# Softmax row sums of a graph attention: from ScalarE's accumulators and GpSimd to two columns of ones in the attention matmuls

## The chip, the cores and the metric

The kernel runs on one core of one Trainium2 chip. A core has five engines that run side by side and meet only through semaphores: TensorE (PE; PEld is its weight load), VectorE (DVE), ScalarE (ACT), GpSimd (POOL) and SyncE (SP, which issues DMAs here). The metric is device microseconds of one execution of the whole program, as the median of several runs.

## The reference

The program is one layer of a graph network: an attention over 2048 nodes with a mask, and then a mixture of eight experts. Only the attention is touched by the change. Cut to that, with `h` the normalised input of 2048 rows by 256 columns:

```python
s1 = (h @ W[:256]) @ a_w
s2 = (h @ W[256:]) @ a_w
e = s1[:, None] + s2[None, :] + a_b
e = where(e >= 0, e, 0.2 * e)
e = where(adj > 0, e, -9e15)
att = softmax(e, axis=1)
x = x + att @ (h @ fc_w + fc_b)
```

Behind it come a second normalisation, the gate (softmax over eight experts, the best two), two layers of 256 by 1024 and 1024 by 256 for each chosen expert, and the weighted sum.

## The kernel before, in words

The attention works on 16 tiles `t` of 128 rows; `par` is the parity of the tile, since most buffers are doubled. For each tile the engines do the following.

- VectorE: `mask` (L861) turns the 128 x 2048 adjacency tile, in place, into 0 or -9e15. `spread_s2` (L871) adds the row `s2_rows` to it, writes `z` and takes the maximum `z_max` along the way.
- ScalarE: `relu_row` (L541) and `relu` (L547, two halves of 1024 columns) make the part that the leaky ReLU adds.
- GpSimd: `leaky` first makes the bias of the exponential in two instructions on 128 x 1 (`e_max`, L425, and `neg_max`, L428), and then adds the ReLU part to `z`, in two halves of 1024 columns (L433).
- ScalarE: `exponent` (L557) makes `probs` of each half, with the row sum of the half going through the engine's accumulator into `half_sums`. GpSimd's `total` (L419) adds the two halves to `row_sum`.
- TensorE: `turn` (L1243) transposes `probs` in four quads of 512 columns. ScalarE rounds the result to `pt_hi` (L521), VectorE makes the rest `pt_lo` (L876, `rest_turned`). `attend` (L1255) multiplies each of the 16 blocks of 128 columns with the values in three passes: `pt_hi` by `v_hi`, `pt_hi` by `v_lo`, `pt_lo` by `v_hi`, all into one accumulator bank `attn_bank[par]`.
- VectorE: `finish_rows` takes the reciprocal of the row sum (L882), multiplies the accumulated rows by it and adds `x` (L885); `statistics` (L825) starts the next normalisation.

The engines work on different tiles at the same time: while TensorE multiplies tile t, GpSimd is at tile t+2 and VectorE masks and spreads tile t+3. The order of the work is written out by hand, one program for each engine, and each engine takes its instructions strictly in turn. VectorE's order within a tile is this:

```python
rest_turned(t, 2)
finish_rows(t - 1, 1 - par)
mask(t + 3, 1 - par, half + (3 + par) // 2)
masked(t + 3)                     # waits for both halves of probs of tile t + 1
vec.wait_ge(x1_ready, t); statistics(t - 1)
rest_turned(t, 3); rest_turned(t + 1, 0)
spread_s2(t + 3, 1 - par)
rest_turned(t + 1, 1)
```

GpSimd's loop over tiles 2 to 15 is `total(t - 2)` and then `leaky(t)`. TensorE's order is `attend(t, q)`, `turn(t + 1, q)` for the four quads q. The first tiles and the last ones are written out without a loop.

Of the kernel before, what the change touches and what calls it, by code (L numbers as in the profile page):

```python
# [23 lines left out]
P = 128  # L24
# [8 lines left out]
def graph_attention_experts(nc, x, adj, gnn_w, a_w, a_b, fc_w, fc_b, gate_w, gate_b, w1, b1, w2, b2, out):  # L33
# [31 lines left out]
    with ctx:  # L65
# [30 lines left out]
        neg_max = sb("neg_max", [P, 2])  # L96
        half_sums = sb("half_sums", [P, T, 2])
        row_sum = sb("row_sum", [P, T])
        row_rcp = sb("row_rcp", [P, T])
# [24 lines left out]
        w2_sb = at("w2_sb", LOW, [P, E, FB, D])  # L124
        A = LOW + E * FB * D * 4
        B, C, X, Z = A + 16 * K, A + 32 * K, A + 48 * K, A + 64 * K

        v_hi = at("v_hi", LOW, [P, T, D], F32R)
        v_lo = at("v_lo", LOW + 16 * K, [P, T, D], F32R)
        s2_rows = at("s2_rows", LOW + 32 * K, [P, N])  # L130
        adj_sb = at("adj_sb", LOW + 40 * K, [P, 2, N])
        relu_part = at("relu_part", LOW + 56 * K, [P, N])
        z = at("z", A, [P, 2, N])
# [128 lines left out]
        e_max_ready = sem("e_max_ready"); e_ready = sem("e_ready"); probs_ready = sem("probs_ready")  # L262
        sum_ready = sem("sum_ready")
        turned = sem("turned"); pt_hi_ready = sem("pt_hi_ready"); pt_lo_ready = sem("pt_lo_ready")
# [93 lines left out]
        def _(pool):  # L358
# [56 lines left out]

            def total(t):

                pool.wait_ge(probs_ready, 2 * t + 2)
                pool.tensor_tensor(row_sum[:, bass.ds(t, 1)], half_sums[:, bass.ds(t, 1), 0],  # L419
                                   half_sums[:, bass.ds(t, 1), 1], ALU.add).then_inc(sum_ready, 1)  # L420

# [16 lines left out]
            with pool.Fori(1, T // 2) as k:  # L438
                for par in range(2):
                    total(2 * k + par - 2)  # L440
                    leaky(2 * k + par, par)
            total(T - 2)
            total(T - 1)


# [73 lines left out]
        def _(act):  # L519
# [30 lines left out]
            def exponent(t, par, half):  # L550
                cols = slice(half * N // 2, (half + 1) * N // 2)
                act.wait_ge(e_ready, 2 * t + half + 1)
                if half == 0:
                    act.wait_ge(neg_max_ready, t + 1)
                if not isinstance(t, int) or t > 1:
                    act.wait_ge(turned, 4 * t + 2 * half - 6)
                act.activation(probs[:, par, cols], z[:, par, cols], ACT.Exp, bias=neg_max[:, par:par + 1],  # L557
                               accum_out=half_sums[:, bass.ds(t, 1), half]).then_inc(probs_ready, 1)

# [45 lines left out]
            def round_value(t):  # L605
                act.wait_ge(v_psum, t + 1)
                copy(v_hi[:, t, :], value_bank[t % 4][:, 0:D]).then_inc(v_hi_ready, 1)

# [178 lines left out]
        def _(vec):  # L787
# [91 lines left out]
            def finish_rows(t, par):  # L879

                vec.wait_ge(sum_ready, t + 1)
                vec.reciprocal(row_rcp[:, bass.ds(t, 1)], row_sum[:, bass.ds(t, 1)]).then_inc(rcp_ready, 1)  # L882
                vec.wait_ge(attn_psum, t + 1)
                vec.wait_ge(rcp_ready, t + 1)
                vec.scalar_tensor_tensor(x_sb[:, bass.ds(t, 1), :], attn_bank[par][:, 0:D].unsqueeze(1),  # L885
                                         row_rcp[:, bass.ds(t, 1)], x_sb[:, bass.ds(t, 1), :],
                                         ALU.mult, ALU.add).then_inc(x1_ready, 1)
# [25 lines left out]
            def rest_value(t):  # L913

                vec.wait_ge(v_hi_ready, t + 1)
                vec.tensor_scalar(s1_pos[:, t:t + 1], value_bank[t % 4][:, D:D + 1], ab_col[:, :], 1 - SLOPE,
                                  ALU.add, ALU.mult).then_inc(s1_ready, 1)
                vec.tensor_tensor(v_lo[:, t, :], value_bank[t % 4][:, 0:D], v_hi[:, t, :].bitcast(F32),
                                  ALU.subtract).then_inc(v_ready, 1)
# [255 lines left out]
        def _(pe):  # L1175
# [70 lines left out]
            def attend(t, par, q):  # L1246
                if q == 0 and (not isinstance(t, int) or t > 1):
                    pe.wait_ge(x1_ready, t - 1)
                pe.wait_ge(pt_lo_ready, 4 * t + q + 1)
                for j in range(JQ):  # L1250
                    block_j = JQ * q + j
                    cols = slice(j * P, (j + 1) * P)
                    passes = ((pt_hi, v_hi), (pt_hi, v_lo), (pt_lo, v_hi))
                    for n, (left, right) in enumerate(passes):
                        mm = pe.matmul(attn_bank[par][:, 0:D], left[:, q, cols], right[:, block_j, :],  # L1255
                                       start=(block_j == 0 and n == 0), stop=(block_j == T - 1 and n == 2))
                if q == QUADS - 1:
                    mm.then_inc(attn_psum, 1)
# [14 lines left out]
            for t in range(T - 4, T):  # L1273
                value(t)
            pe.wait_ge(v_ready, T)
            for t in range(0, 2):
                attention(t, t % 2)
# [181 lines left out]
```

## Time and profile before

| | us |
|---|---|
| runs of the kernel, median (lowest, highest) | 494.42 (492.6, 495.38) |
| profiled execution, from first to last instruction (span) | 494.0 |
| attention matmuls, first to last start | 55.1 to 182.5 |
| expert layers and their scatter, to the end | from 225 |

The profile gives the profiled execution's time as its span, 494.0 us; the median of the runs is 0.42 us above that. Over the whole span PE is busy for 94%, DVE for 75%, ACT for 65% and POOL for 55%, but these are means over stages that have little in common. In the attention POOL is the busiest of the five, in the expert layers PE. TensorE's granted clock is at its full level (1.00) in every stretch of the attention.

### The profile page before, as it was taken

The numbers are of one execution on the slowest core, as the hardware profiler recorded it, in microseconds if no ns is written. First come the engines' busy times: TensorE is split into PE (matmuls) and PEld (weight loads), VectorE is DVE, ScalarE is ACT, GpSimd is POOL, SyncE is SP. The second block draws the span as 40 slices with busy tenths as digits, with TensorE's granted clock in tenths as the row PEclk, the third lists the DMA queues.
The fourth block names the chain that finished last, engine by engine and source line by source line (L and its number), as shares of the span: only waits on it lengthen the run. The fifth ranks groups of instructions, "written<-read, shape, count | busy, mean of one in ns | idle before, by whom it ended". The sixth has DMA issues, their size and how long they took to land.

```text
span 494.0 us, 11124 instructions
## 1 busy us (share of the span) xinstructions
PE 464.6 (94%) x3633; PEld 437.5 (89%) x3633; DVE 371.9 (75%) x644; ACT 321.4 (65%) x582; POOL 273.9 (55%) x246
## 2 busy tenths in 40 slices
PE   7699999999999999986999999999999999999991
PEld 7588899989898994976999999999999999999981
DVE  5968799999998773882787787887877777556670
ACT  1557788888888865011776666666666666679980
POOL 2308699999999800177235555555555544456222
PEclk9989999999999999998999999999999999999997
DMA  7406345463639009962112222212222222231100
GB/s 257 164 5 251 129 158 226 148 234 139 243 135 332 1 29 324 349 195 75 33 17 46 43 38 42 41 34 42 42 42 40 42 32 34 33 44 30 16 3 2
DMA packets 28402, 50.53 MB, mean 102 GB/s; under 512 B 3618, under 2 KB 23028, under 8 KB 26324
## 3 DMA queue, kind: packets, MB, share of 16 engines
q1 hardware_dynamic: 20884, 40.83, 23.5%
q0 software_dynamic: 7488, 9.32, 11.3%
q8 instruction: 17, 0.28, 0.2%
q14 instruction: 13, 0.11, 0.1%
HBM read 41.74 MB, written 9.31 MB: 103 GB/s over the span
## 4 chain that ended last, share of the span: by engine, by line
PE 49%; DMA 1%; DVE 1%; issue 1%; POOLq 0%; ACT 0%; POOL 0%; DVEq 0%; ACTq 0%
PE bank L1409 22%; PE bank L1371 18%; PE bank L1388 5%; PE bank L1354 2%; PE bank L1414 2%; DMA out<-y_sb,add_now 1%; DMA x_rows<-xn_dram,gather_now 1%; POOLq L65 0%; DVE h_lo L1127 0%; DVE w_lo L1102 0%; DVE w_lo L1082 0%; DVE h_hi L1125 0%; ACT w_hi L521 0%; POOL x_rows L470 0%; ACT y_sb L731 0%
## 5 line engine op out<-in xcount | busy, mean ns | idle before, releaser
L486 POOL DMA_INDIRECT out<-y_sb,add_now x39 | 71.2, 1827 | 108.9 <-ACT y_sb L731 89.4
L433 POOL TENSOR_TENSOR z<-z,relu_part 128x1024 f32<-128x1024 f32 x32 | 106.5, 3348 | 2.8 <-ACT relu_part L547 2.5
L721 ACT ACTIVATE h_full<-bank,b_cols 128x256 f32<-128x256 f32 (+1 forms) x184 | 69.5, 444 | 50.4 <-DVE h_lo L1127 48.2
L521 ACT ACTIVATE w_hi<-w_sb 128x1024 fp32r x76 | 78.1, 1058 | 15.4 <-PE bank L1371 13.7
L1409 PE MATMUL bank<-w_hi,h_hi 128*128 128x256 f32 x304 | 86.6, 285 | 0.9 <-DVE w_lo L1102 0.9
L1409 PE MATMUL bank<-w_lo,h_hi 128*128 128x256 f32 x304 | 86.0, 283 | 0.0
L1409 PE MATMUL bank<-w_hi,h_lo 128*128 128x256 f32 x304 | 85.9, 283 | 0.0
L1255 PE MATMUL bank<-v_hi,pt_hi 128*128 128x256 f32 x256 | 77.9, 304 | 4.5 <-DVE pt_lo L876 2.7
L1371 PE MATMUL bank<-xt_hi,w_hi 128*128 128x256 f32 x256 | 74.6, 291 | 0.0
L1371 PE MATMUL bank<-xt_hi,w_lo 128*128 128x256 f32 x256 | 73.1, 286 | 0.0
L1371 PE MATMUL bank<-xt_lo,w_hi 128*128 128x256 f32 x256 | 73.1, 285 | 0.0
L1255 PE MATMUL bank<-v_hi,pt_lo 128*128 128x256 f32 x256 | 72.4, 283 | 0.0
L1255 PE MATMUL bank<-v_lo,pt_hi 128*128 128x256 f32 x256 | 72.3, 282 | 0.0
L1102 DVE TENSOR_TENSOR w_lo<-w_sb,w_hi 128x1024 fp32r<-128x1024 f32 x44 | 52.0, 1223 | 22.4 <-ACT w_hi L521 22.3
L1409 PEld LDWEIGHTS bank<-w_hi,h_hi 128*128 128x128 f32 x304 | 58.3, 192 | 1.1 <-issue 1.1
L1409 PEld LDWEIGHTS bank<-w_lo,h_hi 128*128 128x128 f32 x304 | 58.3, 192 | 0.0
L1409 PEld LDWEIGHTS bank<-w_hi,h_lo 128*128 128x128 f32 x304 | 58.3, 192 | 0.0
L1255 PEld LDWEIGHTS bank<-v_hi,pt_hi 128*128 128x128 f32 x256 | 48.8, 191 | 10.0 <-DVE pt_lo L876 8.6
L1125 DVE CAST h_hi<-h_full 128x512 fp32r<-128x512 f32 x78 | 34.4, 441 | 30.6 <-PE bank L1409 26.5
L470 POOL DMA_INDIRECT x_rows<-xn_dram,gather_now x39 | 43.5, 1114 | 24.0 <-issue 14.4
L1127 DVE TENSOR_TENSOR h_lo<-h_full,h_hi 128x512 fp32r<-128x512 f32 x78 | 54.3, 696 | 2.7
L1371 PEld LDWEIGHTS bank<-xt_hi,w_hi 128*128 128x128 f32 x256 | 49.8, 195 | 0.2 <-ACT h_full L721 0.2
(197 smaller groups left out, 1072.1 us busy)
## 6 DMA issues: line engine op xcount, KB each, us to landing
adj_sb<-adj SPq DMA_DIRECT2D x16, 1024.0 KB, 4.8
w_sb<-L_ffn_W SPq DMA_DIRECT2D x16, 512.0 KB, 5.6
w_sb<-L_ffn_W SPq DMA_DIRECT2D x8, 1024.0 KB, 11.9
x_sb<-x SPq DMA_DIRECT2D x4, 512.0 KB, 5.3
out<-x_sb SPq DMA_DIRECT2D x4, 512.0 KB, 6.5
xn_dram<-xn SPq DMA_DIRECT2D x4, 512.0 KB, 5.3
x_rows<-xn_dram,gather_now POOLq DMA_INDIRECT x39, 2.9
out<-y_sb,add_now POOLq DMA_INDIRECT x39, 3.9
```

The lines of the kernel that those rows point to most:

```text
L433: pool.tensor_tensor(z[:, par, cols], z[:, par, cols], relu_part[:, cols], ALU.add)\
L470: pool.indirect_dma_start(out=x_rows[:, par, h, :], out_offset=None, in_=xn2_dram, in_offset=bass.IndirectOffsetOnAxis(ap=gather_now[:, pa ...
L486: pool.indirect_dma_start(out=out, out_offset=bass.IndirectOffsetOnAxis(ap=add_now[:, par, h:h + 1], axis=0), in_=y_sb[:, par, h, :], in_o ...
L521: return act.activation(dst, src, ACT.Copy)
L721: act.activation(h_full[:, b % 2, i * n:(i + 1) * n], h_bank[k][:, i * n:(i + 1) * n], ACT.Relu, bias=b1_cols[:, bass.ds(e * FB + m * b + ...
L1102: vec.tensor_tensor(lo[:, rows, :].unsqueeze(1), w2_sb[:, bass.ds(e, 1), rows, :], hi[:, rows, :].bitcast(F32).unsqueeze(1), ALU.subtract) ...
L1125: vec.tensor_copy(hi, full).then_inc(h_hi_ready, 1)
L1127: vec.tensor_tensor(h_lo[:, blocks, cols], full, hi.bitcast(F32), ALU.subtract)\
L1255: mm = pe.matmul(attn_bank[par][:, 0:D], left[:, q, cols], right[:, block_j, :], start=(block_j == 0 and n == 0), stop=(block_j == T - 1 a ...
L1371: mm = pe.matmul(h_bank[b][:, i * TILE:(i + 1) * TILE], left[:, d, cols], right[:, par, d, :], start=(n == 0), stop=(n == len(passes) - 1))
L1388: mm = pe.matmul(h_bank[k][:, i * P:(i + 1) * P], w1_full[:, d, cols], xt_full[:, par, d, 0:P], start=(d == 0), stop=(d == DB - 1))
L1409: mm = pe.matmul(y[:, 0:D], left[:, fb, rows], right[:, fb, :], start=(fb == 0 and right is hi and left is h_hi), stop=False)
```

## The change

ScalarE's exponential no longer writes sums, `half_sums`, `row_sum` and GpSimd's `total` go, and `v_hi` gets two more columns that GpSimd fills with ones once, ahead of its loop. Two of the three passes of the attention multiply 258 columns instead of 256, so that column 256 of the accumulator bank holds the row sum of the rounded and the remaining part of the weights. The reciprocal reads it there, and so waits for the last matmul of the tile instead of for GpSimd. Buffers behind `v_hi` move by 1 KiB in each partition.

```diff
-        v_hi = at("v_hi", LOW, [P, T, D], F32R)
-        v_lo = at("v_lo", LOW + 16 * K, [P, T, D], F32R)
+        v_hi = at("v_hi", LOW, [P, T, DX], F32R)
+        v_lo = at("v_lo", LOW + 17 * K, [P, T, D], F32R)
...
-            def total(t):
-
-                pool.wait_ge(probs_ready, 2 * t + 2)
-                pool.tensor_tensor(row_sum[:, bass.ds(t, 1)], half_sums[:, bass.ds(t, 1), 0],
-                                   half_sums[:, bass.ds(t, 1), 1], ALU.add).then_inc(sum_ready, 1)
+            pool.tensor_copy(v_hi[:, :, D:DX], ones[:, 0:2 * T].rearrange("p (t c) -> p t c", c=DX - D))\
+                .then_inc(v_ones, 1)
...
             with pool.Fori(1, T // 2) as k:
                 for par in range(2):
-                    total(2 * k + par - 2)
                     leaky(2 * k + par, par)
-            total(T - 2)
-            total(T - 1)
...
-                act.activation(probs[:, par, cols], z[:, par, cols], ACT.Exp, bias=neg_max[:, par:par + 1],
-                               accum_out=half_sums[:, bass.ds(t, 1), half]).then_inc(probs_ready, 1)
+                act.activation(probs[:, par, cols], z[:, par, cols], ACT.Exp, bias=neg_max[:, par:par + 1])\
+                    .then_inc(probs_ready, 1)
...
-                vec.wait_ge(sum_ready, t + 1)
-                vec.reciprocal(row_rcp[:, bass.ds(t, 1)], row_sum[:, bass.ds(t, 1)]).then_inc(rcp_ready, 1)
                 vec.wait_ge(attn_psum, t + 1)
+                vec.reciprocal(row_rcp[:, bass.ds(t, 1)], attn_bank[par][:, D:D + 1]).then_inc(rcp_ready, 1)
                 vec.wait_ge(rcp_ready, t + 1)
...
-                    passes = ((pt_hi, v_hi), (pt_hi, v_lo), (pt_lo, v_hi))
-                    for n, (left, right) in enumerate(passes):
-                        mm = pe.matmul(attn_bank[par][:, 0:D], left[:, q, cols], right[:, block_j, :],
+                    passes = ((pt_hi, v_hi, DX), (pt_hi, v_lo, D), (pt_lo, v_hi, DX))
+                    for n, (left, right, width) in enumerate(passes):
+                        mm = pe.matmul(attn_bank[par][:, 0:width], left[:, q, cols], right[:, block_j, :],
...
             pe.wait_ge(v_ready, T)
+            pe.wait_ge(v_ones, 1)
```

What it moves in the engines' programs is seen in two places. The first is the start of GpSimd's loop body, which is the first of the two tiles in it; `z` stands here for one half of 1024 columns. Before:

```order
L438 ISA
L419 ISA [waits probs_ready]
L419 REGISTER_ALU
L419 TENSOR_TENSOR row_sum<-half_sums 128x1
L424 ISA
L425 TENSOR_TENSOR e_max<-z_max,relu_max 128x1 [waits relu_ready]
L427 REGISTER_ALU
L428 TENSOR_TENSOR neg_max<-e_max,minus_one 128x1 [waits e_max_ready]
L432 REGISTER_ALU
L433 TENSOR_TENSOR z<-z,relu_part 128x1024 [waits relu_ready]
```

Now the same place reads as follows:

```order
L433 ISA
L420 TENSOR_TENSOR e_max<-z_max,relu_max 128x1 [waits relu_ready]
L422 REGISTER_ALU
L423 TENSOR_TENSOR neg_max<-e_max,minus_one 128x1 [waits e_max_ready]
L427 REGISTER_ALU
L428 TENSOR_TENSOR z<-z,relu_part 128x1024 [waits relu_ready]
```

The sum and its wait are gone, and `e_max` stands directly behind the second half of `z` of the tile before; nothing else has moved. The second place is on VectorE, from the last `pt_lo` ahead of the finishing of a tile to the mask, in the loop. Before:

```order
L876 TENSOR_TENSOR pt_lo<-bank,pt_hi 128x512 [waits pt_hi_ready]
L882 ISA [waits sum_ready]
L882 RECIPROCAL row_rcp<-row_sum 128x1
L885 ISA [waits rcp_ready,attn_psum]
L885 SCALAR_TENSOR_TENSOR x_sb<-bank,row_rcp,x_sb 128x256
L860 ISA
L861 TENSOR_SCALAR adj_sb<-adj_sb 128x2048 [waits adj_in1]
```

Now:

```order
L868 TENSOR_TENSOR pt_lo<-bank,pt_hi 128x512 [waits pt_hi_ready]
L874 ISA [waits attn_psum]
L874 RECIPROCAL row_rcp<-bank 128x1
L876 ISA [waits rcp_ready]
L876 SCALAR_TENSOR_TENSOR x_sb<-bank,row_rcp,x_sb 128x256
L852 ISA
L853 TENSOR_SCALAR adj_sb<-adj_sb 128x2048 [waits adj_in1]
```

The same number of instructions stands here in the same order; the wait for the tile's last matmul has moved from behind the reciprocal to ahead of it, and the reciprocal's source is the accumulator bank.

## Rows read from the trace of the kernel before

**Rows 1.** Windows: stretch, then busy us (instructions) of each engine, PE clock, DMA
```profile
55.00:63.00 8.00, 7.95 (x68) 7.95 (x69) 5.47 (x7) 8.00 (x15) 5.33 (x4) 1.00 0.17 67
66.93:158.41 91.48, 88.44 (x711) 83.47 (x711) 83.93 (x109) 74.40 (x121) 90.62 (x55) 1.00 0.55 203
```

**Rows 2.** Waits from 66 to 164 us: who waited for whom, us, times, longest
```profile
ACT probs L557 <- POOL z L433: 14.4, 24, 1.2
...
PEld bank L1255 <- DVE pt_lo L876: 8.6, 22, 0.6
```

**Rows 3.** POOL's timeline around one tile: start, us, instruction
```profile
100.20 6.81 POOL L433 TENSOR_TENSOR z<-z,relu_part 128x1024 f32<-128x1024 f32 x2
...
106.98 1.17 POOL L419 TENSOR_TENSOR row_sum<-half_sums  x1
...
108.51 6.79 POOL L433 TENSOR_TENSOR z<-z,relu_part 128x1024 f32<-128x1024 f32 x2
```

**Rows 4.** POOL's sum: first and last of the twelve long ones, and the next
```profile
65.06 1.18 POOL L419 TENSOR_TENSOR row_sum<-half_sums  x1
...
156.88 1.18 POOL L419 TENSOR_TENSOR row_sum<-half_sums  x1
...
165.18 0.19 POOL L419 TENSOR_TENSOR row_sum<-half_sums  x1
```

**Rows 5.** DVE's timeline around the same tile
```profile
101.78 2.98 DVE L871 CUSTOM_DVE_ANT_0 z<-adj_sb,s_rows 128x2048 f32<-128x2048 f32 x1
...
105.89 0.15 DVE L882 RECIPROCAL row_rcp<-row_sum  x1
...
106.24 0.48 DVE L885 SCALAR_TENSOR_TENSOR x_sb<-bank,row_rcp,x_sb 128x256 f32 x1 [0.21 <-DVE row_rcp L882]
...
106.64 1.46 DVE L861 TENSOR_SCALAR adj_sb<-adj_sb 128x2048 f32<-128x2048 f32 x1
...
108.59 0.43 DVE L825 BATCH_NORM_STATS2 stats<-x_sb  x1 [0.49 <-ACT probs L557]
```

**Rows 6.** POOL's timeline where no sum stands ahead of e_max
```profile
44.12 1.17 POOL L425 TENSOR_TENSOR e_max<-z_max,relu_max 128x1 f32<-128x1 f32 x1
...
45.51 2.38 POOL L433 TENSOR_TENSOR z<-z,relu_part 128x1024 f32<-128x1024 f32 x1
```

**Rows 7.** DVE's timeline, the mask at that place
```profile
43.67 1.57 DVE L861 TENSOR_SCALAR adj_sb<-adj_sb 128x2048 f32<-128x2048 f32 x1
```

**Rows 8.** Lines by form: DVE on one column that it reads from PSUM
```profile
L916 DVE TENSOR_SCALAR s_pos<-bank,ab_col 128x1 f32<-128x1 f32 x16 | 3.4, 214 | 2.9 <-ACT v_hi L521 2.6
```

**Rows 9.** PE's timeline: two attention matmuls of 256 columns
```profile
105.88 0.28 PE L1255 MATMUL bank<-v_hi,pt_hi 128*128 128x256 f32 x1
...
106.00 0.28 PE L1255 MATMUL bank<-v_lo,pt_hi 128*128 128x256 f32 x1
```

**Rows 10.** ACT's timeline around the tile of group 3
```profile
102.87 1.15 ACT L557 ACTIVATE probs<-z,neg_max 128x1024 f32<-128x1024 f32 x1 [0.76 <-POOL z L433]
...
107.21 1.16 ACT L557 ACTIVATE probs<-z,neg_max 128x1024 f32<-128x1024 f32 x1 [0.50 <-POOL z L433]
108.27 0.18 ACT L557 ACTIVATION_READ_ACCUMULATOR probs<-z,neg_max  x1
108.35 0.58 ACT L521 ACTIVATE pt_hi<-bank 128x512 fp32r<-128x512 f32 x1
```

**Rows 11.** PE's timeline: matmuls of 258 columns, and the next of 256
```profile
34.27 0.28 PE L1231 MATMUL bank<-fc_lo,xn_t_hi 128*128 128x258 f32 x1
34.39 0.28 PE L1231 MATMUL bank<-fc_hi,xn_t_lo 128*128 128x258 f32 x1
34.60 0.38 PE L1233 MATMUL bank<-fcb_parts,ones_r 33*128 33x256 f32 x1
```

**Rows 12.** DVE's timeline: the last tile is finished
```profile
182.79 0.48 DVE L885 SCALAR_TENSOR_TENSOR x_sb<-bank,row_rcp,x_sb 128x256 f32<-128x256 f32 x1 [0.45 <-PE bank L1255]
```

More of the change, by code:

```diff
@@ L96, in graph_attention_experts @@
         neg_max = sb("neg_max", [P, 2])
-        half_sums = sb("half_sums", [P, T, 2])
-        row_sum = sb("row_sum", [P, T])
         row_rcp = sb("row_rcp", [P, T])
@@ L124, in graph_attention_experts @@
         w2_sb = at("w2_sb", LOW, [P, E, FB, D])
-        A = LOW + E * FB * D * 4
+        A = LOW + E * FB * D * 4 + K
         B, C, X, Z = A + 16 * K, A + 32 * K, A + 48 * K, A + 64 * K
-        v_hi = at("v_hi", LOW, [P, T, D], F32R)
-        v_lo = at("v_lo", LOW + 16 * K, [P, T, D], F32R)
-        s2_rows = at("s2_rows", LOW + 32 * K, [P, N])
-        adj_sb = at("adj_sb", LOW + 40 * K, [P, 2, N])
-        relu_part = at("relu_part", LOW + 56 * K, [P, N])
+        v_hi = at("v_hi", LOW, [P, T, DX], F32R)
+        v_lo = at("v_lo", LOW + 17 * K, [P, T, D], F32R)
+        s2_rows = at("s2_rows", LOW + 33 * K, [P, N])
+        adj_sb = at("adj_sb", LOW + 41 * K, [P, 2, N])
+        relu_part = at("relu_part", LOW + 57 * K, [P, N])
         z = at("z", A, [P, 2, N])
@@ L262, in graph_attention_experts @@
         e_max_ready = sem("e_max_ready"); e_ready = sem("e_ready"); probs_ready = sem("probs_ready")
-        sum_ready = sem("sum_ready")
+        v_ones = sem("v_ones")
         turned = sem("turned"); pt_hi_ready = sem("pt_hi_ready"); pt_lo_ready = sem("pt_lo_ready")
@@ L606, in round_value @@
                 act.wait_ge(v_psum, t + 1)
-                copy(v_hi[:, t, :], value_bank[t % 4][:, 0:D]).then_inc(v_hi_ready, 1)
+                copy(v_hi[:, t, 0:D], value_bank[t % 4][:, 0:D]).then_inc(v_hi_ready, 1)
             for t in range(0, 2):
@@ L917, in rest_value @@
                                   ALU.add, ALU.mult).then_inc(s1_ready, 1)
-                vec.tensor_tensor(v_lo[:, t, :], value_bank[t % 4][:, 0:D], v_hi[:, t, :].bitcast(F32),
+                vec.tensor_tensor(v_lo[:, t, :], value_bank[t % 4][:, 0:D], v_hi[:, t, 0:D].bitcast(F32),
                                   ALU.subtract).then_inc(v_ready, 1)
```

## The prediction

> **What bounds the kernel now.** The page's busy shares name TensorE, but over the whole span, and the change lies in the attention alone. So I read the windows first: in the 91.48 us from 66.93 to 158.41, eleven tiles, GpSimd is busy for 90.62 us, TensorE's weight loads for 83.47 and VectorE for 83.93 [rows 1]. GpSimd is the one without a gap. The waits agree: ScalarE waits 14.4 us for GpSimd's `z`, and TensorE's weight loads wait 8.6 us for VectorE's `pt_lo` [rows 2], which makes 8.6 / 11 = 0.78 us a tile that TensorE has to spare. The period is the distance of two first halves of `z`, 108.51 - 100.20 = 8.31 us [rows 3]; over the eleven tiles it is 91.48 / 11 = 8.32.
>
> Next I asked what GpSimd does in 8.31 us. Two halves of `z` take 6.81; then comes the sum, 1.17 us for 128 x 1, which is odd: the same instruction takes 0.19 at 165.18 [rows 3, 4]. VectorE's timeline explains it. The mask is issued at 106.64, when the second half of `z` still runs (it ends at 100.20 + 6.81 = 107.01), and ends at 106.64 + 1.46 = 108.10; the sum ends at 106.98 + 1.17 = 108.15 [rows 3, 5]. At the first of the twelve long ones the sum ends at 66.24, at the last at 158.06 [rows 4]. At 165.18 there is no mask left to make. So nearly all of the 1.17 us is a wait for the mask, and the mask in turn gets going only when `z` is done. GpSimd and VectorE take turns.
>
> Whether `e_max` would wait in the sum's place is shown by one spot in the first tiles, where no sum stands between `z` and `e_max`: there `e_max` itself takes 1.17 us, from 44.12 to 45.29, and the mask runs from 43.67 to 45.24 [rows 6, 7]. The next `z` starts at 45.51, 0.27 us behind the end of that mask. In the loop, with the sum, `z` starts at 108.51, 0.41 behind the end of the mask at 108.10 [rows 3, 5].
>
> The Trainium skill has a rule for this (SBUF — State Buffer, section "Who interferes with whom"): VectorE in a two-port mode and GpSimd share one pair of ports under an exclusive lock, and whoever issued first holds it for a whole instruction while the other stands still. By that rule the wait belongs to whatever GpSimd issues next, and the change gains only the sum's own time, which is the forecast below; by the face of the sum's row it would gain the wait, which is rival A. The row at 44.12 agrees with the rule.
>
> **The change part by part.**
>
> *GpSimd's sum.* Per tile the gap between mask and `z` falls from 0.41 to 0.27, so 0.14 us. Twelve sums are on the path: 12 x 0.14 = 1.7 us. From below the gain is nothing (if what is left of the loop's register work takes the same 0.41), from above 12 x 1.17 = 14 us, cut by VectorE's own cycle as worked out under the rivals. I take 1.7, since the row at 44.12 is the same instruction in the same position.
>
> *Does the mask keep its turn?* It does as long as it is issued before the second half of `z` ends; its lead is 107.01 - 106.64 = 0.37 us. What stands ahead of it is the reciprocal, which now reads PSUM. A VectorE instruction on one column from PSUM takes 0.214 us [rows 8], the reciprocal from SBUF 0.15 [rows 5]; so the lead shrinks by 0.06. The new wait for the tile's last matmul ends late only if TensorE is late: at 105.88 it multiplies with the second quad of the next tile [rows 9], so the last group of this tile lies more than a quad back, and today's product behind the reciprocal waits for the reciprocal (0.21 us), not for TensorE [rows 5]. Behind the waiting reciprocal are queued the mask, the statistics and two `pt_lo`, for which TensorE waits; I cost all of it at nothing in the loop, under the lead of 0.37.
>
> *ScalarE's accumulators.* Each of 32 exponentials loses a read of 0.18 us, of which 108.35 - 108.27 = 0.08 us is not overlapped [rows 10]. In the loop ScalarE waits for `z` anyway, 0.50 and 0.76 us [rows 10], and VectorE's earlier start behind it ends in its wait for the first half of `z`: the spread is issued at 101.78, but `z` ends its half only 0.2 before the exponential at 102.87 [rows 5, 10]. So nothing there. Only in the first tile is ScalarE full, 8.00 of 8.00 us [rows 1]; two or three such reads there are 0.2 us gained.
>
> *TensorE's columns.* 512 of 768 matmuls get two more columns. Matmuls of 258 columns start 34.39 - 34.27 = 0.12 us apart, those of 256 likewise 106.00 - 105.88 = 0.12 [rows 9, 11]. In the loop 0.78 us a tile cover whatever it is; in the last two tiles, where TensorE no longer waits, some 64 wide matmuls by less than 0.001 us are 0.1 at most.
>
> *The ones.* A copy of 128 x 32 on GpSimd, ahead of its first `e_max`; TensorE needs it when its attention starts at 55. GpSimd has time there (5.33 of 8.00 busy even from 55 to 63 [rows 1]). Nothing.
>
> *The end.* For the last tile TensorE is waited for (0.45 us, the product starts at 182.79 [rows 12]), and the reciprocal was made ahead of it. Now it follows the last matmul: 106.24 - 105.89 = 0.35 from its start to the product's [rows 5], with the 0.06 for PSUM. That is +0.4 us on the path.
>
> The sum: -1.7 - 0.2 + 0.1 + 0.4 = -1.4 us, bounds from +0.5 (no gain at all) to -2.0 (12 x 0.19, the sum's whole own time [rows 4], with the same other terms) outside the rivals. The end of the attention is handed on unchanged, since after it everything waits for the last rows. The span of 494.0 us becomes 492.6; the median of the runs stands 0.4 above that span, so I predict 493.0.
>
> **The rivals.** What a measurement of this kernel can tell from no change is about 0.5%, 2.5 us.
>
> A, the wait goes with the sum. If `e_max` were not held up, GpSimd would need 8.31 - 1.17 = 7.14 us a tile, and VectorE would be next: its cycle is 8.31 less the 0.49 it idles ahead of the statistics [rows 5], so 7.82. Gain 12 x 0.49 = 5.9 us and 0.2, less 0.5: 488.8. For it speaks the 1.17 in the sum's row, and that twelve sums have it; against it the `e_max` at 44.12.
>
> B, nothing is gained in the loop: the remaining register work and waits fill the same 0.41 us. Then only the end's +0.5 and the 0.2 of the first tile are left: 494.7. For it speaks that the spot at 44.12 is outside the loop, where waits are constants; against it that three of the loop's rows ahead of `e_max` are gone with the sum.
>
> C, slower: TensorE loses time each time the width changes. Each of 16 blocks goes 258, 256, 258, which is two changes, 32 a tile, 512 in all. The one change in the trace, from 258 to 256 columns, starts 34.60 - 34.39 = 0.21 us behind the matmul before, 0.09 more than usual [rows 11]; that matmul also goes from 128 rows to 33. It decides from 0.78 / 32 = 0.024 us a change; at 0.09 it is 32 x 0.09 = 2.9 us a tile, less 0.78 in fourteen tiles: 16 x 2.9 - 14 x 0.78 = 35 us, 529. Against it: the width is a count within one accumulation group, and the change in the count of rows can have cost the 0.09 as well.
>
> **How the numbers follow.** The forecast has 0.60, A 0.11, B 0.22, C 0.07. The forecast's own range is 491.7 to 494.5; with B, and the scatter of medians whose runs lay between 492.6 and 495.38, I give 490.2 to 495.2. That leaves out A and C, 0.18. Faster by over 0.5% (below 491.95) is A and a sixth of the forecast, 0.21; slower by over 0.5% is C and a little of B, 0.09; the rest, 0.70, is within.
>
> **What would show it.** In the changed kernel the row of `e_max` in the loop should take about 1.17 us and end with the mask, and `z` should start 0.27 behind the mask's end, with a period of 8.17; that is the core. If `e_max` is at 0.19 and the period at 7.8, it is A. If the distance from mask to `z` is still 0.41, it is B. If wide and narrow matmuls start over 0.14 us apart and TensorE no longer waits for `pt_lo`, it is C. The mask should still be issued 0.3 us ahead of `z`'s end. The last product should start about 0.4 us behind the last matmul's result. The prediction is wrong if the period moves by more than 0.3 us either way, or if the gain of the loop does not arrive at the end of the attention.

## The result, and the profile after

The changed kernel takes 492.11 us (median of 6 runs, 490.98 to 492.35), the kernel before 493.70 (6 runs, 492.6 to 495.38): a ratio of 0.9955 with a 95% interval of 0.9934 to 0.9976, so 1.2 to 3.3 us less. The prediction was 493.0, between 490.2 and 495.2, and a change of under 0.5%; both came so. Its sum was -1.4 us; the ratio makes it -2.2, the difference of the two medians -1.6.

The attention's loop is again where to look first. Windows of the changed kernel, the stretch that answers to the second line of [rows 1]; the columns are the stretch, its length, and the busy time (instructions) of PE, PEld, DVE, ACT and POOL, then PE's granted clock, DMA share and GB/s:

```profile
63.68:153.39 89.71, 88.63 (x716) 84.12 (x715) 84.77 (x111) 72.78 (x100) 88.84 (x46) 1.00 0.54 205
```

The same eleven tiles take 89.71 us instead of 91.48. POOL is still the engine without a gap (88.84). It runs 46 instructions instead of 55, and they still fill the time. So the question is what the smaller number bought. POOL's timeline around one tile, answering to [rows 3] (start, duration, instruction):

```profile
96.31 6.81 POOL L428 TENSOR_TENSOR z<-z,relu_part 128x1024 f32<-128x1024 f32 x2
103.08 1.17 POOL L420 TENSOR_TENSOR e_max<-z_max,relu_max 128x1 f32<-128x1 f32 x1
104.33 0.19 POOL L423 TENSOR_TENSOR neg_max<-e_max,minus_one 128x1 f32<-128x1 f32 x1
104.47 6.80 POOL L428 TENSOR_TENSOR z<-z,relu_part 128x1024 f32<-128x1024 f32 x2
```

The sum is gone, and `e_max`, which took 0.18 behind it in the kernel before, now takes the sum's 1.17 us. The wait has moved to the next instruction. The period is 104.47 - 96.31 = 8.16 us, 8.155 over eleven tiles ((153.39 - 63.68) / 11). VectorE at the same time, answering to [rows 5]:

```profile
102.00 0.15 DVE L874 RECIPROCAL row_rcp<-bank 128x1 f32 x1
102.30 0.48 DVE L876 SCALAR_TENSOR_TENSOR x_sb<-bank,row_rcp,x_sb 128x256 f32 x1
102.70 1.51 DVE L853 TENSOR_SCALAR adj_sb<-adj_sb 128x2048 f32<-128x2048 f32 x1
104.53 0.43 DVE L817 BATCH_NORM_STATS2 stats<-x_sb  x1 [0.33 <-ACT probs L549]
...
106.07 2.95 DVE L863 CUSTOM_DVE_ANT_0 z<-adj_sb,s_rows 128x2048 f32<-128x2048 f32 x1
```

The mask ends at 102.70 + 1.51 = 104.21, `e_max` at 104.25, and `z` starts at 104.47, 0.26 behind the mask; before it was 0.41. The mask was issued 0.42 us before the `z` in front of it ended (96.31 + 6.81 = 103.12). At the last tile, where no mask is left to make, `e_max` is back at its own time:

```profile
152.00 1.17 POOL L420 TENSOR_TENSOR e_max<-z_max,relu_max 128x1 f32<-128x1 f32 x1
...
160.16 0.19 POOL L420 TENSOR_TENSOR e_max<-z_max,relu_max 128x1 f32<-128x1 f32 x1
```

TensorE does not lose to the change of width (PE's timeline, answering to [rows 9, 11]); starts stand 0.11 to 0.12 us apart, whichever width follows which:

```profile
100.13 0.28 PE L1246 MATMUL bank<-v_hi,pt_hi 128*128 128x258 f32 x1
100.25 0.28 PE L1246 MATMUL bank<-v_lo,pt_hi 128*128 128x256 f32 x1
100.36 0.28 PE L1246 MATMUL bank<-v_hi,pt_lo 128*128 128x258 f32 x1
```

Its weight loads still wait for `pt_lo`, 6.2 us in the loop instead of 8.6 [rows 2] (waits between 66 and 164 us: who for whom, us, times, longest):

```profile
ACT probs L549 <- POOL z L428: 12.5, 24, 0.8
PEld bank L1246 <- DVE pt_lo L868: 6.2, 21, 0.4
```

At the end of the attention the reciprocal now stands behind the last matmul (VectorE, answering to [rows 12]), while TensorE goes on with the transposes of the normalised rows:

```profile
177.78 0.17 DVE L874 RECIPROCAL row_rcp<-bank 128x1 f32<-128x1 f32 x1 [0.60 <-PE bank L1246]
177.98 0.48 DVE L876 SCALAR_TENSOR_TENSOR x_sb<-bank,row_rcp,x_sb 128x256 f32<-128x256 f32 x1
```

**A trap in comparing the two traces.** The spans differ by 494.0 - 489.5 = 4.5 us, twice the measured gain. The first rows that can be compared, `probs` of the first tile's second half on ScalarE, already differ by 54.70 - 52.12 = 2.58 us, ahead of the loop in which the change works. The windows show why. First the kernel before, then the changed one, both from 24 to 26 us:

```profile
24.00:26.00 2.00, 2.00 (x7) 1.42 (x6) 1.50 (x3) 0.00 (x0) 0.00 (x0) 0.50 0.00 0
```

```profile
24.00:26.00 2.00, 2.00 (x15) 1.74 (x14) 1.54 (x3) 0.58 (x2) 0.00 (x0) 1.00 0.03 8
```

TensorE's granted clock is 0.50 (1.2 GHz) in the one execution and 1.00 (2.4 GHz) in the other, and it made 7 and 15 matmuls. A second execution of the kernel before, the first experiment below, settles whether that belongs to the change. Until then I compare distances inside a trace: from that `probs` to the first small instruction of GpSimd that the mask holds up, and from there to the end of the attention.

| distance, us | before | after | difference |
|---|---|---|---|
| `probs` to the first held-up instruction (65.06 - 54.70, 62.29 - 52.12) | 10.36 | 10.17 | -0.19 |
| from there to the first `z` of the loop (66.93, 63.68) | 1.87 | 1.39 | -0.48 |
| eleven periods to the last held-up `z` (158.41, 153.39) | 91.48 | 89.71 | -1.77 |
| from there to TensorE's transposes behind its last attention matmul (182.59, 177.58) | 24.18 | 24.19 | +0.01 |

That is -2.43 us, inside the interval of the times. The rest of the program, from those transposes to the end of the span, takes 311.4 us before and 311.9 after.

### The profile page after: what moved, and what is told of

Its sections match the earlier page's. It is cut to its first block, busy times and chain, and to the rows that moved or that the text cites. A ratio compares the mean times of both kernels' runs of the same rounds, so it can differ in the third digit from the quotient of the medians.

```text
span 489.5 us, 10998 instructions
## 1 busy us (share of the span) xinstructions
PE 461.4 (94%) x3633; PEld 435.0 (89%) x3633; DVE 372.3 (76%) x644; ACT 318.8 (65%) x550; POOL 271.7 (56%) x231
## 4 chain that ended last, share of the span: by engine, by line
PE 49%; DMA 1%; DVE 1%; issue 1%; POOLq 0%; ACT 0%; POOL 0%; DVEq 0%; ACTq 0%
PE bank L1401 22%; PE bank L1363 18%; PE bank L1380 5%; PE bank L1346 2%; PE bank L1406 2%; DMA out<-y_sb,add_now 1%; DMA x_rows<-xn_dram,gather_now 1%; POOLq L65 0%; DVE h_lo L1118 0%; DVE w_lo L1093 0%; DVE w_lo L1073 0%; DVE h_hi L1116 0%; ACT w_hi L513 0%; POOL x_rows L462 0%; ACT y_sb L723 0%
## 5 line engine op out<-in xcount | busy, mean ns | idle before, releaser
L1246 PE MATMUL bank<-v_hi,pt_hi 128*128 128x258 f32 x256 | 78.1, 305 | 2.3 <-DVE v_lo L909 1.1
L1246 PE MATMUL bank<-v_hi,pt_lo 128*128 128x258 f32 x256 | 72.3, 282 | 0.0
L462 POOL DMA_INDIRECT x_rows<-xn_dram,gather_now x39 | 44.7, 1147 | 24.1 <-issue 14.4
```

The lines of the kernel that those rows point to most:

```text
L462: pool.indirect_dma_start(out=x_rows[:, par, h, :], out_offset=None, in_=xn2_dram, in_offset=bass.IndirectOffsetOnAxis(ap=gather_now[:, pa ...
L1246: mm = pe.matmul(attn_bank[par][:, 0:width], left[:, q, cols], right[:, block_j, :], start=(block_j == 0 and n == 0), stop=(block_j == T - ...
```

## The experiments

Theory P is the prediction's: the first instruction that GpSimd issues behind `z` is held up until the mask ends, whatever it is, and only an instruction's own issue time comes and goes with it. Each experiment changes the kernel after, but for the first, which is the kernel before unchanged.

### The kernel before, once more

> The kernel before, once more, with a profile. It tells apart two readings of the 2.6 us by which the two profiled executions differ ahead of the attention, where TensorE was granted half its clock from about 22 to 29 us in the profile of before and the full clock in that of after. If the clock there is the execution's own matter, this profile may show either level, and the distance from the first blocked small operation of GpSimd to the end of the attention is the same as in the first profile (about 117 us) whichever it shows. If the change itself sets the clock, this profile has the half clock there again. The loop's period should be 8.31 us.

Measured: 493.81 us, ratio 0.9996 (0.9984 to 1.0008). So with ten runs here, and 25 of the kernel before beside them, about a tenth of a per cent is told apart; the kernels with two runs below have intervals of 0.3 to 0.6% to either side. ScalarE's `probs` starts at 52.55 here, against 54.70 in the first profile of the same kernel, and the granted clock from 24 to 26 us is full:

```profile
24.00:26.00 2.00, 2.00 (x14) 1.69 (x14) 1.99 (x4) 0.15 (x1) 0.00 (x0) 1.00 0.03 8
```

So 2.15 of the 2.58 us are a matter of the execution, not of the change. Here the clock was at its lower level earlier, 0.50 from 18 to 20 us, and the attention did not start as late. The distances repeat: 10.38 to the first held-up instruction (62.93 - 52.55), 117.52 from there to the transposes (180.45), against 117.53 in the first profile and 115.29 in the changed kernel. One or two hundredths of a microsecond between two executions make these distances finer than the times. The rest of the program takes 311.2 us here, so it varies by a few tenths between executions of one kernel.

### The sum back on GpSimd

```diff
...
+            pool.memset(half_sums[:, :, :], 1.0).then_inc(sums_set, 1)
+            pool.wait_ge(sums_set, 1)
+            def total(t):
+                pool.wait_ge(probs_ready, 2 * t + 2)
+                pool.tensor_tensor(row_sum[:, bass.ds(t, 1)], half_sums[:, bass.ds(t, 1), 0],
+                                   half_sums[:, bass.ds(t, 1), 1], ALU.add).then_inc(sum_ready, 1)
...
                 for par in range(2):
+                    total(2 * k + par - 2)
                     leaky(2 * k + par, par)
+            total(T - 2)
+            total(T - 1)
```

It adds constants that nobody reads; the divisor still comes from the ones in the matmuls, and ScalarE's accumulators stay out.

> The changed kernel with GpSimd's sum of two columns put back in its old place in the loop; it adds two constant columns and nobody reads the result. Theory P (GpSimd and VectorE take turns at something they share, the sum cost only its own issue): the period goes back from 8.155 to about 8.31 us, the sum takes 1.17 us and e_max 0.19, and the time is 2.0 to 2.4 us above the changed kernel (12 gaps of 0.16, and 0.3 at the loop's entry). Theory S (the gain came from ScalarE's accumulators): the period stays near 8.16 and the time within 0.5 us of the changed kernel.

Measured: 494.02 us, ratio 1.0002 (0.9988 to 1.0016). All of the gain is gone. The time is 1.9 us above the changed kernel's, a little under the 2.0 to 2.4 expected. POOL's timeline, and VectorE's mask beside it:

```profile
98.40 6.79 POOL L439 TENSOR_TENSOR z<-z,relu_part 128x1024 f32<-128x1024 f32 x2
105.15 1.18 POOL L425 TENSOR_TENSOR row_sum<-half_sums  x1
106.29 0.19 POOL L431 TENSOR_TENSOR e_max<-z_max,relu_max 128x1 f32<-128x1 f32 x1
106.55 0.19 POOL L434 TENSOR_TENSOR neg_max<-e_max,minus_one 128x1 f32<-128x1 f32 x1
106.70 6.79 POOL L439 TENSOR_TENSOR z<-z,relu_part 128x1024 f32<-128x1024 f32 x2
```

```profile
104.77 1.52 DVE L867 TENSOR_SCALAR adj_sb<-adj_sb 128x2048 f32<-128x2048 f32 x1
```

The sum takes the long row again and ends at 106.33, the mask at 106.29; `e_max` is at 0.19, and the period is 106.70 - 98.40 = 8.30. From the first held-up instruction to the transposes it is 180.68 - 63.64 = 117.04 us, 1.75 more than in the changed kernel: 0.146 for each of twelve sums. It is also 0.49 less than in the kernel before (117.53), although this kernel has the sum. 0.33 of that lies at the loop's entry (65.18 - 63.64 = 1.54 against 1.87), where the kernel before shows in both executions an idle 0.27 to 0.28 us ahead of `z` that nothing in the profile releases:

```profile
66.93 6.81 POOL L433 TENSOR_TENSOR z<-z,relu_part 128x1024 f32<-128x1024 f32 x2 [0.28 <-issue]
```

That stall went with the change, but not with the sum, and did not come back with it. What it is stays open; so does the other 0.16, which lies in the eleven periods (91.32 us here, 91.48 and 91.49 in the kernel before).

### ScalarE's accumulators back

```diff
-                act.activation(probs[:, par, cols], z[:, par, cols], ACT.Exp, bias=neg_max[:, par:par + 1])\
-                    .then_inc(probs_ready, 1)
+                act.activation(probs[:, par, cols], z[:, par, cols], ACT.Exp, bias=neg_max[:, par:par + 1],
+                               accum_out=half_sums[:, bass.ds(t, 1), half]).then_inc(probs_ready, 1)
```

> The changed kernel with the accumulator output of the exponentials put back; nobody reads it. Theory P: the period stays at 8.155 us, VectorE's idle time ahead of the statistics grows from 0.33 to about 0.42 us, and only the first tile gets 0.2 us longer; the time is within 0.4 us of the changed kernel. Theory S: the period goes back to about 8.3 us and the time rises by 2 us.

Measured: 492.34 us, ratio 0.9960 (0.9947 to 0.9973): nearly all of the gain is still there. The period is 8.15. The distance from `probs` to the first held-up instruction is 62.97 - 52.60 = 10.37 us, as in the kernel before, which has the accumulators too (10.36, 10.38). Without them it is 10.17 and, in the kernel with the sum back, 10.18 (63.64 - 53.46). So the accumulators cost 0.2 us, in the first tiles alone; behind them the distance is 115.34 against 115.29. VectorE's wait ahead of the statistics grew to 0.49, a little more than expected, and hides the rest.

### The mask in a form that accumulates

```diff
...
-                vec.tensor_scalar(adj_sb[:, par, :], adj_sb[:, par, :], 0.0, MASKED, ALU.is_le, ALU.mult)\
+                vec.tensor_scalar(adj_sb[:, par, :], adj_sb[:, par, :], 0.0, MASKED, ALU.is_le, ALU.mult,
+                                  accum_out=mask_sum[:, par:par + 1])\
```

In this form the instruction no longer leaves the mask's values in the tile, so the kernel computes another attention and serves for its times alone.

> The changed kernel with the mask instruction also writing an accumulator column that nobody reads; the same 2048 columns are masked. The SBUF page of the Trainium skill (SBUF — State Buffer, Who interferes with whom) says that this form of the instruction does not enter the two-port mode. If so, e_max should take 0.19 us instead of 1.17 because GpSimd is no longer shut out, while the mask takes about 2.2 us instead of 1.2, so that VectorE's own cycle of 7.82 becomes about 8.5 us and sets the period: 3 to 5 us slower than the changed kernel. If the form of the instruction makes no difference to the sharing, e_max still ends with the mask, whatever its length.

Measured: 505.81 us, ratio 1.0244 (1.0209 to 1.0278). On GpSimd the wait is gone, as expected, for `e_max` and for `z` (POOL's timeline):

```profile
64.38 0.18 POOL L421 TENSOR_TENSOR e_max<-z_max,relu_max 128x1 f32<-128x1 f32 x1
...
64.78 4.81 POOL L429 TENSOR_TENSOR z<-z,relu_part 128x1024 f32<-128x1024 f32 x2
...
103.72 2.40 POOL L429 TENSOR_TENSOR z<-z,relu_part 128x1024 f32<-128x1024 f32 x1 [0.63 <-ACT relu_part L540]
108.78 0.19 POOL L421 TENSOR_TENSOR e_max<-z_max,relu_max 128x1 f32<-128x1 f32 x1 [2.66 <-ACT relu_max L534]
```

But the time is 12 us above the kernel before and almost 14 above the changed one, where 3 to 5 were expected. VectorE's timeline says why:

```profile
63.88 2.28 DVE L854 TENSOR_SCALAR_CACHE_REDUCE adj_sb<-adj_sb 128x2048 f32<-128x2048 f32 x1
...
100.95 2.28 DVE L854 TENSOR_SCALAR_CACHE_REDUCE adj_sb<-adj_sb 128x2048 f32<-128x2048 f32 x1
103.15 0.08 DVE L854 DVE_READ_ACCUMULATOR adj_sb<-adj_sb 128x1 f32 x1
103.55 0.43 DVE L818 BATCH_NORM_STATS2 stats<-x_sb  x1 [0.31 <-DVE adj_sb L854]
...
105.08 3.18 DVE L865 CUSTOM_DVE_ANT_0 z<-adj_sb,s_rows 128x2048 f32<-128x2048 f32 x1
...
110.10 2.28 DVE L854 TENSOR_SCALAR_CACHE_REDUCE adj_sb<-adj_sb 128x2048 f32<-128x2048 f32 x1
```

Two of GpSimd's rows start beside a mask, the one of 63.88 to 66.16. The `e_max` at 64.38 takes 0.18, where the same place in the changed kernel shows 1.17, and the two halves of `z` from 64.78 take 4.81, twice their own 2.40. The 0.19 at 108.78 shows nothing of this, as no mask runs beside it. The mask takes 2.28 us and has a read behind it, and the period is 110.10 - 100.95 = 9.15. That is 1.0 more than in the changed kernel, and it lies on VectorE: from the start of the mask to the statistics 2.60 instead of 1.83, of which 0.31 is a wait for its own read, and 3.18 instead of 2.95 for the spread. GpSimd idles 2.66 us for what ScalarE makes of VectorE's maximum. I had priced the longer mask as if it would fill VectorE's idle time ahead of the statistics; that idle time stayed. The experiment shows that the form of the mask decides whether it holds GpSimd up, and that the wait is cheaper than this way around it. The Trainium skill says (SBUF — State Buffer, section "Who interferes with whom") that the lock concerns VectorE in a two-port mode, which this instruction does not enter when it writes out its accumulator, or with two inputs in SBUF. By that rule the slower form, with one input, leaves GpSimd alone, and the 0.18 and the 4.81 agree.

### Half of the mask

```diff
-                vec.tensor_scalar(adj_sb[:, par, :], adj_sb[:, par, :], 0.0, MASKED, ALU.is_le, ALU.mult)\
+                vec.tensor_scalar(adj_sb[:, par, 0:N // 2], adj_sb[:, par, 0:N // 2], 0.0, MASKED, ALU.is_le, ALU.mult)\
```

The mask is made for half of the columns only; the others are left unmasked.

> The changed kernel with the mask made for the first 1024 of the 2048 columns only (the adjacency of the others goes in as it is, so half of the mask's work is left out). Theory P: the mask's part behind the end of z halves from 1.09 to about 0.56 us, and e_max, which does not depend on it, shrinks with it from 1.17 to about 0.64 us; the period falls from 8.155 to about 7.6 us, 6 us in all. Theory O (e_max's 1.17 us are its own): e_max stays at 1.17 and the period at 8.15.

Measured: 486.31 us, ratio 0.9849 (0.9810 to 0.9887). POOL's and VectorE's timelines:

```profile
101.62 0.64 POOL L420 TENSOR_TENSOR e_max<-z_max,relu_max 128x1 f32<-128x1 f32 x1
102.34 0.19 POOL L423 TENSOR_TENSOR neg_max<-e_max,minus_one 128x1 f32<-128x1 f32 x1
102.48 6.82 POOL L428 TENSOR_TENSOR z<-z,relu_part 128x1024 f32<-128x1024 f32 x2
```

```profile
101.22 0.99 DVE L853 TENSOR_SCALAR adj_sb<-adj_sb 128x1024 f32<-128x1024 f32 x1
103.07 0.43 DVE L817 BATCH_NORM_STATS2 stats<-x_sb  x1 [0.86 <-ACT probs L549]
```

The same 128 x 1 instruction takes 0.64 instead of 1.17 because a mask elsewhere is half as long, and the two end together again (102.26 and 102.21). The period falls by as much, to 7.64 us. This is the plainest proof of P: the duration in GpSimd's row belongs to VectorE's instruction. It also speaks against a number of the prediction's rival A, that VectorE's own cycle is 7.82. At a period of 7.64 it still idles 0.86, and with the 0.52 us that the mask lost given back its cycle would be 7.30. The 7.82 took the waits inside VectorE's rows for work: its mask and its spread stretch with GpSimd's `z` (the spread takes 2.95 us in the changed kernel's loop, 2.44 here).

### No small instruction on GpSimd

```diff
             def leaky(t, par):
-                pool.wait_ge(relu_ready, 3 * t + 1)
-                pool.tensor_tensor(e_max[:, par:par + 1], z_max[:, par:par + 1],
-                                   relu_max[:, par:par + 1], ALU.add).then_inc(e_max_ready, 1)
-                pool.wait_ge(e_max_ready, t + 1)
-                pool.tensor_tensor(neg_max[:, par:par + 1], e_max[:, par:par + 1], minus_one[:, :], ALU.mult)\
-                    .then_inc(neg_max_ready, 1)
...
+                act.activation(e_max[:, par:par + 1], z_max[:, par:par + 1], ACT.Identity, scale=-1.0)\
+                    .then_inc(e_max_ready, 1)
+            def neg_row(t, par):
+                act.wait_ge(relu_ready, 3 * t + 1)
+                act.wait_ge(e_max_ready, t + 1)
+                act.activation(neg_max[:, par:par + 1], relu_max[:, par:par + 1], ACT.Identity, scale=-1.0,
+                               bias=e_max[:, par:par + 1]).then_inc(neg_max_ready, 1)
```

> The changed kernel with e_max and neg_max, too, taken from GpSimd: ScalarE makes the bias of the exponential in two activations on one column (minus z_max, then minus relu_max plus that). GpSimd's loop is then the two halves of z alone. Theory P: z starts within 0.1 us of the end of the mask instead of 0.27 behind it, the wait now lies in the first half of z itself (about 1.1 us longer), and the period falls to about 7.95 us, near VectorE's own cycle of 7.82; the time falls by 2 to 3 us against the changed kernel. Theory O (the first small operation behind z costs 1.17 us by itself on GpSimd): the period falls to VectorE's 7.82 at once or to TensorE's 7.5, and z shows no longer time. A rival for the loss: ScalarE's two more activations, 0.2 us each, come into the way of the exponentials, and nothing is gained.

Measured: 486.79 us (485.8 to 487.51), ratio 0.9848 (0.9832 to 0.9864). This version beats both kernels: 5.3 us under the changed one, 7.3 under the kernel before in the same comparison (494.13). POOL now runs `z` after `z` without a break, so its timeline is one row; the grouped view of that line from 96 to 113 us shows the durations in ns (least, median, most), and the same view of the changed kernel stands below it:

```profile
L422 POOL TENSOR_TENSOR z<-z,relu_part x6: 3374/3917/4461, 93.8 to 112.7; 128x1024 f32<-128x1024 f32 x6
```

```profile
L428 POOL TENSOR_TENSOR z<-z,relu_part x5: 2393/2402/4461, 96.3 to 112.6; 128x1024 f32<-128x1024 f32 x5
```

In the changed kernel the first half of a tile's `z` takes 2.40 us and the second, beside the spread, 4.46. So a busy row of GpSimd is not all work: an estimate from these rows is that of its 8.16 us a tile it stands still for about 3.0, 0.98 in `e_max` (1.17 - 0.19) and 2.06 in the second half of `z` (4.46 - 2.40). Without the small instructions the first half takes 3.37: now `z` itself carries the mask's remainder, the part of the mask behind the end of the `z` before, 0.97 us. So removing two instructions did not remove the wait either. What went is their issue time: the mask comes every 7.76 us (VectorE's timeline), 0.40 less than with the two.

```profile
101.18 1.52 DVE L859 TENSOR_SCALAR adj_sb<-adj_sb 128x2048 f32<-128x2048 f32 x1
...
108.94 1.52 DVE L859 TENSOR_SCALAR adj_sb<-adj_sb 128x2048 f32<-128x2048 f32 x1
```

That is twice what I expected, and so is the gain in time (5.3 us instead of 2 to 3): I had counted 0.2 for the two, from the number for VectorE's own cycle that was itself too high.

### One small instruction on GpSimd

The kernel above, with the sum's lines of the second experiment added to it.

> The kernel with the bias of the exponential on ScalarE (period 7.76 us in the attention loop, two instructions on 128 x 1 fewer on GpSimd), but the sum of the two halves back on GpSimd as the one small instruction between the halves of z of two tiles (it adds two constants, as ScalarE's accumulators stay out). Theory P, GpSimd's first instruction behind z is held up by the mask whoever it is, and each small instruction costs its own issue time besides: the sum takes 1.17 us and ends with the mask, and the period comes to lie between 7.76 and 8.16 at about 7.95 (0.2 for the one instruction, half of the 0.40 that went with two), the time at about 489 us. Rival Q, the sum has a cost of its own, apart from the place behind z: the period is 7.76 + 1.17 = 8.9 and the time above 498. Rival R, VectorE's cycle and not GpSimd set the 7.76: the sum is hidden, period 7.76, time 486.8.

Measured: 489.12 us, ratio 0.9897 (0.9839 to 0.9955). POOL's timeline, and VectorE's mask beside it:

```profile
96.05 6.81 POOL L433 TENSOR_TENSOR z<-z,relu_part 128x1024 f32<-128x1024 f32 x2
102.81 1.20 POOL L425 TENSOR_TENSOR row_sum<-half_sums  x1
103.95 6.81 POOL L433 TENSOR_TENSOR z<-z,relu_part 128x1024 f32<-128x1024 f32 x2
```

```profile
102.43 1.52 DVE L873 TENSOR_SCALAR adj_sb<-adj_sb 128x2048 f32<-128x2048 f32 x1
```

The sum carries the wait (it ends at 104.01, the mask at 103.95), the period is 103.95 - 96.05 = 7.90, 0.05 under the forecast, and by the period Q and R are out; two runs alone would not tell R's 486.8 us apart. With this the four periods stand in a row: no small instruction 7.76, the sum alone 7.90, `e_max` and `neg_max` 8.16, all three 8.30 to 8.32. A small instruction whose inputs are there costs 0.15 us; the pair, in which `neg_max` waits for `e_max`, 0.40. In every one of them the mask's remainder of about 1 us is still paid.

### The last rows made late

```diff
...
+                if isinstance(t, int) and t == T - 1:
+                    for i in range(3):                     # 16 in the second kernel
+                        vec.reciprocal(lateness[:, i:i + 1], attn_bank[par][:, D:D + 1])
                 vec.scalar_tensor_tensor(x_sb[:, bass.ds(t, 1), :], ...
```

> The changed kernel with three more reciprocals of one column on VectorE, into a column that nothing reads, between the last tile's reciprocal and its product: 0.3 to 0.6 us more at the end of the attention. Theory H, the last rows have room to spare: TensorE's second group of the gate's matmuls, 6.01 us behind the attention's last matmul in the changed kernel (183.59 - 177.58), stays at 6.01, since ScalarE's copy for it ends at 181.89, 1.70 before. Rival S, every delay of the last product is handed on: 6.3 to 6.6 us.

> The same with sixteen more reciprocals, 1.6 to 3.2 us. Theory H: what goes beyond the room of about 1.4 to 1.7 us is handed on, so the second group of the gate's matmuls starts 6.0 to 7.8 us behind the last matmul of the attention, less than the full delay. Rival S: 7.6 to 9.2 us, the full delay.

Each was run once (493.22 and 492.21 us); their answer is in distances. With three, the last product starts 179.38 - 178.76 = 0.62 us behind TensorE's first transposes, 0.22 more than in the changed kernel (177.98 - 177.58 = 0.40), and the second group of the gate's matmuls stays where it was, at 184.78 - 178.76 = 6.02. With sixteen it is 179.84 - 178.37 = 1.47, 1.07 more, and the second group comes at 184.88 - 178.37 = 6.51, so 0.50 is handed on. The delays came out shorter than expected (0.3 to 0.6 and 1.6 to 3.2), but S is out, since it hands all of them on. The place was another than I had said: TensorE idles already ahead of the first group (PE's and ScalarE's timelines of the kernel with sixteen):

```profile
180.12 1.50 PE L1190 MATMUL bank<-ones,ident 128*128 128x128 f32 x12
182.05 1.88 PE L1288 MATMUL bank<-xn_t,gate_ws 128*8 128x512 f32 x4 [0.43 <-ACT xn_t L514]
```

```profile
181.22 0.20 ACT L518 ACTIVATE spread<-newton 128x2 f32<-128x2 f32 x1 [1.62 <-DVE newton L800]
181.33 0.58 ACT L514 ACTIVATE xn_t<-bank 128x512 f32<-128x512 f32 x1
```

There ScalarE has a small instruction for the last rows (at 181.22), which waits for VectorE, in front of a copy that TensorE needs (at 181.33). The room in the changed kernel is 1.07 - 0.50 = 0.57 us, not 1.4 to 1.7.

## Why the prediction came out as it did

**The wait passes on: right.** `e_max` at 1.17 ending with the mask, `z` 0.26 behind the mask (0.27 forecast), a period of 8.155 (8.17). The half mask and the kernels with no, one, two and three small instructions show the mechanism, and not only that it fits. Rival A fell with it, and so did B, by which the 0.41 us behind the mask would have stayed. The Trainium skill's rule (SBUF — State Buffer, section "Who interferes with whom"), that whoever issued first holds the pair for a whole instruction, agrees: the mask issued at 102.70 gets going only when `z` is through at 103.12, and then `e_max` stands until 104.21.

**The sum's price: right.** 12 x 0.14 = 1.7 us forecast; the kernel with the sum back gives 12 x 0.146 = 1.75.

**The loop as a whole: under-sized.** From before to after the path loses 2.25 us there, 0.5 more than the sum accounts for: 0.33 at the loop's entry, and 0.16 more in the periods whose cause no run shows. The prediction read the gap ahead of `z` in the middle of the loop and not at its entry, where the row said `issue`.

**The accumulators: right.** 0.2 us forecast, 0.19 and 0.20 measured, in the first tiles and nowhere else.

**TensorE's columns: nothing, where 0.1 was put down.** Fourteen steps of the last blocks take 1.70 us (175.76 to 177.46) and took 1.68 (180.79 to 182.47), so rival C's 0.024 us a change is nowhere to be seen.

**Mask and reciprocal: right in sign, not in size.** The mask leads by 0.42, not 0.3. The reciprocal from PSUM takes 0.15 to 0.17 us, from SBUF 0.14 to 0.15; the 0.06 taken from another instruction was not there.

**The end: the step that missed.** "+0.4 us on the path": the last product starts 0.20 us later, counted from TensorE's transposes behind its last attention matmul (0.20 before, 182.79 - 182.59; 0.40 now). Even that is not on the path: the second group of the gate's matmuls stands 6.01 us behind those transposes, where it stood at 6.02. The step took the wait in VectorE's row [rows 12] for the path and did not ask what TensorE does meanwhile. It transposes 16 blocks of earlier rows and runs 12 matmuls of filling work, and the late-rows kernels put the room at 0.57 us.

**The base.** The prediction put 0.4 us between span and time. The changed kernel's profiled execution took 491.26 us at a span of 489.5, and the second execution of the kernel before 493.39 at 491.6: 1.8 in both. So the first profile, with its 494.0, stands for a time of about 495.8, an execution held back by the clock before 30 us, and the small surcharge hid that. The median that the prediction started from, 494.42, was of three runs; of six it is 493.70.

Summed, the misses are +0.5 in the loop, 0.1 on TensorE and 0.4 at the end, all to the same side: -2.4 instead of -1.4. That is also outside the sum's own bound of -2.0, which had nothing for the loop's entry and kept the 0.5 us of losses. The forecast's own range of 491.7 to 494.5 does not follow from those bounds either, which give 492.4 to 494.9 about 494.42. The 493.0 landed 0.9 above the median, of which 0.7 is the base. That the forecast of -1.4 is near the -1.6 of the medians is luck in part; the distances, which are finer, say -2.43.

## What to carry to other kernels

A long row of a tiny instruction names a victim. No semaphore joins `e_max` to the mask, so engines that meet only through semaphores in the program still hold each other up. Look for what runs on the other engine until the same instant, and ask which instruction will be the victim next before counting the row as a gain. Here deleting an instruction of 1.17 us was worth 0.15, while halving the neighbour's mask was worth almost six microseconds, and moving the other two small instructions to an engine with room was worth 0.40 a tile. When two profiles are compared, begin with a stretch that the change does not touch, and use distances inside each trace.

## What the runs showed of the hardware

- A VectorE mask of 128 x 2048 without an accumulator takes 1.22 us with GpSimd idle; issued while GpSimd works, 1.43 to 1.64 (the kernel before, the sum alone), and the next GpSimd instruction, of one column or 1024, waits about 1 us for its end. In the accumulating form it takes 2.28 us, and GpSimd's instructions beside it their own 0.18 and, for two halves of `z`, 4.81.
- GpSimd's `z` half of 128 x 1024 takes 2.40 us alone and 4.46 when VectorE's spread of two inputs runs at its start. Where `z` was first, it kept its 2.40 and the spread took 3.18 instead of 2.28 (the accumulating form, `z` at 103.72).
- The granted clock of TensorE between 24 and 28 us was at the lower level in one execution of the kernel before and at the full one in another, and the start of the attention stood 2.15 us apart in them (54.70 and 52.55).
